# Masks and row maxima of attention scores: one subtraction and one minimum over four heads, in place of one fused instruction per head

## The edit

In place of four fused instructions (add the mask, negate, take the row minimum, one for each head) `masked` issues one subtraction, mask minus scores, over the four heads at once from PSUM into SBUF, waits for its semaphore, and then issues one minimum along the last axis over what it wrote. The masks change sign (`BIG` in place of `-BIG`). The reciprocals of the sums go through a helper with one semaphore in place of two; they are the same instructions in the same order.

```diff
--- before.py
+++ after.py
@@ -12,6 +12,7 @@
 
 
 
+import itertools
 from contextlib import ExitStack
 
 import concourse.bass as bass
@@ -321,7 +322,7 @@
             soft_ready = sem("soft_ready")
             hot_ready, picked_ready = sem("hot_ready"), sem("picked_ready")
             place_ready, list_row_ready = sem("place_ready"), sem("list_row_ready")
-            inv_ready, xinv_ready = sem("inv_ready"), sem("xinv_ready")
+            inv_ready, added = sem("inv_ready"), sem("added")
             place_step, norm1_step, norm2_step, rsqrt_step, route_step, weigh_step = (
                 sem(n) for n in ("place_step", "norm1_step", "norm2_step", "rsqrt_step", "route_step", "weigh_step"))
 
@@ -462,7 +463,7 @@
                     nc.gpsimd.affine_select(out=ident[:, :], in_=ident[:, :], compare_op=ALU.not_equal, fill=1.0,
                                             base=0, pattern=[[-1, P]], channel_multiplier=1).then_inc(consts, 1)
 
-                    nc.gpsimd.affine_select(out=causal[:, :], in_=causal[:, :], compare_op=ALU.is_ge, fill=-BIG,
+                    nc.gpsimd.affine_select(out=causal[:, :], in_=causal[:, :], compare_op=ALU.is_ge, fill=BIG,
                                             base=0, pattern=[[-1, P]], channel_multiplier=1).then_inc(consts, 1)
 
                     nc.gpsimd.affine_select(out=before_b[:, :], in_=before_b[:, :], compare_op=ALU.is_gt, fill=0.0,
@@ -744,26 +745,33 @@
                         weight_low(nc.vector.tensor_tensor, dve, n)
                     dve.wait_ge(consts, 21)
 
+                    additions = itertools.count(1)
+
                     def masked(dst, bank, bias, least):
 
-                        for h in range(GH):
-                            last = nc.vector.tensor_tensor_reduce(dst[:, h, :], bank[:, h * P:(h + 1) * P], bias[:, :], -1.0, float("inf"),
-                                                                  ALU.add, ALU.min, least[:, h:h + 1])
-                        return last
+                        nc.vector.tensor_tensor(dst[:, :, :], spread(bias[:, :], 1, GH), bank[:, :].rearrange("p (h k) -> p h k", h=GH),
+                                                ALU.subtract).then_inc(added, 1)
+                        dve.wait_ge(added, next(additions))
+                        return nc.vector.tensor_reduce(least[:, :], dst[:, :, :], AX.X, ALU.min)
+
+                    inversions = itertools.count(1)
+
+                    def inverse(dst, src):
+
+                        nc.vector.reciprocal(dst[:, :], src[:, :]).then_inc(inv_ready, 1)
+                        dve.wait_ge(inv_ready, next(inversions))
 
                     def normalise(t, s, between=None):
 
                         if t.live(0):
                             dve.wait_ge(exped, t.item(0) * NG + (s + 1))
-                            nc.vector.reciprocal(inv[:, :], total[s % 2][:, :]).then_inc(inv_ready, 1)
-                            dve.wait_ge(inv_ready, t.item(0) * NG + (s + 1))
+                            inverse(inv, total[s % 2])
                             nc.vector.tensor_tensor(prob[s % 2][:, :, :], prob[s % 2][:, :, :], spread(inv[:, :], 2, P), ALU.mult).then_inc(normed, 1)
                         if between:
                             between()
                         if t.live(2):
                             dve.wait_ge(xexped, t.item(2) * NG + (s + 1))
-                            nc.vector.reciprocal(xinv[:, :], xtotal[s % 2][:, :]).then_inc(xinv_ready, 1)
-                            dve.wait_ge(xinv_ready, t.item(2) * NG + (s + 1))
+                            inverse(xinv, xtotal[s % 2])
                             nc.vector.tensor_tensor(xprob[s % 2][:, :, :], xprob[s % 2][:, :, :], spread(xinv[:, :], 2, P), ALU.mult).then_inc(xnormed, 1)
 
                     def pair_products(t, s):
@@ -948,7 +956,7 @@
                                     last.then_inc(moved["xv"], 1)
                                 if t.live(1):
                                     dve.wait_ge(mask_in[t.two(1)], (t.pair(1) + 1) * 16)
-                                    nc.vector.tensor_scalar(xmask[t.two(1)][:, :], mask_s[t.two(1)][:, :], 0.0, -BIG,
+                                    nc.vector.tensor_scalar(xmask[t.two(1)][:, :], mask_s[t.two(1)][:, :], 0.0, BIG,
                                                             ALU.is_equal, ALU.mult).then_inc(xmask_ready, 1)
                                 place_tokens(t)
```

## The computation

```python
def attn(x_q, w_q, w_k, w_v, w_o):                 # H, DQK, DV = 16, 64, 64
    q = einsum('ntc,hdc->nhtd', x_q, w_q)          # k and v likewise
    a = einsum('nhtd,nhsd->nhts', q, k) / sqrt(64)
    a = where(causal_forbidden[None, None], -inf, a)
    a = softmax(a, axis=3)
    return einsum('nhts,nhsd->nthd', a, v).reshape(...) @ w_o

def xattn(q, k, v, mask, Wq, bq, ...):             # 16 heads of 16
    scores = einsum('bhqd,bhkd->bhqk', qh, kh) / sqrt(16)
    scores = where(mask[:, None, :, :] == 0, -1e9, scores)
    attn = softmax(scores, axis=-1)
    return einsum('bhqk,bhkd->bhqd', attn, vh)... @ Wo.T + bo

# x and ctx: 128 x 128 x 256; mask: 128 x 128 x 128 (int32), all float32 otherwise
x = layernorm(x + attn(x, ...))
x = layernorm(x + xattn(x, ctx, ctx, mask, ...))
x = layernorm(x + ffn(x, ...))     # two groups of 32 experts, top 2 of each, SwiGLU 256 -> 128 -> 256
```

## Baseline

| | |
|---|---|
| time, median of 3 | 5879.59 us (5872.15 to 5880.17) |
| profiled execution | 5872.9 us, span 5871.1 us |
| TensorE matmul (PE) busy | 5196.4 us, 89% |
| VectorE (DVE) busy | 4332.5 us, 74% |
| ScalarE (ACT) busy | 3414.8 us, 58% |
| GpSimd (POOL) busy | 2690.8 us, 46% |
| from 2000 to 3000 us: PE, DVE, ACT, POOL busy | 994.9, 850.5, 699.9, 391.4 us |
| granted TensorE clock from 2000 to 3000 us | 1.00 |
| masks, four instructions a group (L750), prob and xprob | 2 x 2048 instructions, mean 285 ns, 470.6 and 470.5 us busy |

### Profiler output for the unedited kernel

The page is one execution under the profiler, slowest core; times in us unless marked ns, Lnnn a source line. Parts: engine busy times, 40 slices in busy tenths (PEclk is TensorE's granted clock), DMA queues, the critical chain, the costliest instruction groups (busy, mean ns, idle before and its releaser), DMA issues. The chain is left out here.

```text
span 5871.1 us, 137121 instructions
## 1 busy us (share of the span) xinstructions
PE 5196.4 (89%) x35657; PEld 4111.2 (70%) x35658; DVE 4332.5 (74%) x21105; ACT 3414.8 (58%) x13128; POOL 2690.8 (46%) x2725
## 2 busy tenths in 40 slices
PE   7999999999999999999999999999489997777500
PEld 6888888888888888888888888887367765555300
DVE  5888888888888888888888888888463334444477
ACT  4677677676677767667667667767234443333212
POOL 3334343343434334343433434344345547777676
PEclk9999999999999999999999999999699999999855
DMA  2000000000000000000000000000345456776666
GB/s 84 21 20 19 22 18 21 21 19 19 19 23 18 21 21 19 20 18 23 19 19 21 19 20 18 23 19 15 113 155 143 141 172 199 206 207 202 188 207 192
DMA packets 355794, 402.94 MB, mean 69 GB/s; under 512 B 63283, under 2 KB 309046, under 8 KB 354742
## 3 DMA queue, kind: packets, MB, share of 16 engines
q1 hardware_dynamic: 263782, 229.82, 12.2%
q0 software_dynamic: 68864, 143.50, 9.7%
q10 hardware_dynamic: 22608, 23.08, 1.1%
HBM read 265.88 MB, written 130.29 MB: 67 GB/s over the span
## 5 line engine op out<-in xcount | busy, mean ns | idle before, releaser
L519 POOL DMA_INDIRECT list_d<-token,place x512 | 506.0, 988 | 1137.0 <-DVE place L846 1019.2
L487 POOL TENSOR_TENSOR yTl<-yT,yTh 128x256 fp32r<-128x256 f32 x512 | 407.4, 796 | 1028.0 <-DVE yTh L898 1025.3
L682 ACT ACTIVATE prob<-prob,negmax 128x128 f32<-128x128 f32 x2048 | 798.5, 394 | 118.9 <-DVE negmax L750 118.7
L682 ACT ACTIVATE xprob<-xprob,xnegmax 128x128 f32<-128x128 f32 x2048 | 793.4, 392 | 5.3 <-DVE xnegmax L750 5.3
L1112 POOL DMA_INDIRECT xg<-x_d,who x576 | 547.7, 951 | 420.9 <-DVE who L1294 188.7
L700 ACT COPY probT<-bank 128x512 f32<-128x512 f32 x512 | 300.8, 587 | 739.6 <-PE bank L631 739.6
L1182 PE MATMUL bank<-moe,xgT 128*128 x2304 | 630.2, 397 | 11.7 <-ACT xgT L1210 11.7
L1306 DVE COPY y<-bank 128x256 f32<-128x256 f32 x576 | 244.3, 424 | 509.8 <-PE bank L1198 483.8
L613 PE MATMUL bank<-kD,qT 128*128 128x256 f32 x2048 | 578.7, 405 | 0.0
L623 PE MATMUL bank<-xkD,xqT 128*128 128x512 f32 x1024 | 524.7, 594 | 2.6 <-DVE xnegmax L750 2.6
L760 DVE TENSOR_TENSOR prob<-prob,inv 128x512 f32<-128x512 f32 x512 | 505.5, 987 | 17.6
(11 more groups left out here) (231 smaller groups left out, 15281.9 us busy)
## 6 DMA issues: line engine op xcount, KB each, us to landing
y_d<-y SPq DMA_DIRECT2D x576, 128.0 KB
xT_s<-xT SPq DMA_DIRECT2D x128, 128.0 KB, 2.5
x<-x SPq DMA_DIRECT2D x128, 128.0 KB, 2.0
cT<-cT SPq DMA_DIRECT2D x128, 128.0 KB, 2.0
x_d<-x SPq DMA_DIRECT2D x128, 128.0 KB, 2.0
x2c<-x_d SPq DMA_DIRECT2D x128, 128.0 KB
acc_d<-acc SPq DMA_DIRECT2D x128, 128.0 KB
sum<-acc_d SPq DMA_DIRECT2D x128, 128.0 KB, 2.7
```

The costliest lines, as they stand in the source:

```text
L487: nc.gpsimd.tensor_tensor(yT_p[1][:, c, :], yT[:, c, :], yT_p[0][:, c, :].bitcast(F32), ALU.subtract).then_inc(y_split, 1)
L519: nc.gpsimd.indirect_dma_start(list_d[:, :], bass.IndirectOffsetOnAxis(ap=place[p][:, j:j + 1].bitcast(U32), axis=0), token[p][:, :], None ...
L682: last = nc.scalar.activation(dst[:, h, :], dst[:, h, :], ACT.Exp, bias=src_bias[:, h:h + 1], scale=-1.0, accum_out=acc[:, h:h + 1])
```

## Timing with the edit

New time over old: 1.0372, so slower.

| | before | after |
|---|---|---|
| time, median of 8 | 5875.11 us (5870.64 to 5880.17) | 6093.47 us (6086.26 to 6100.28) |
| ratio | | 1.0372, 95% interval 1.036 to 1.0383 |
| span of the profiled execution | 5871.1 us | 6089.9 us |

The change makes the kernel 3.7% slower, by 218 us. The prediction said 6100 us.

What follows compares the result with a forecast made beforehand. The prediction took VectorE's late handovers to a 99.5% busy TensorE in the first stage as the bound: about 1.75 us per item times 128 items, 224 us more than about 5880, so 6100 us, range 5970 to 6220.

Steps and rivals of the forecast that it cites:

- A group of four heads costs 0.48 us more: VectorE's masks, first stage: two passes of 0.68 us, about 1.33 us with wait and overlap, against 0.85: 0.48 us more.
- The first two steps' work goes nearly all into slack: VectorE's 1.5 us idle per item for ScalarE's exponentials swallows one step's 0.96 us and most of the step before.
- the sum: Added VectorE work reaching TensorE from the third and fourth steps: about 1.75 us per item, times 128 items, 224 us.
- TensorE's transposes wait for the third step's xprob once per item, 0.4 us: Before the change, TensorE's transposes already wait for the normalised cross probabilities, so VectorE has no wait ahead of them.
- The third and fourth steps' work reaches TensorE, less small slack: Both steps' 0.96 us reach TensorE at its transposes and query product, less small slack: about 1.75 us per item.
- The strongest way to the other side: TensorE's queue hides VectorE's delays, VectorE's 15% idle takes all 3.8 us; time stays at 5880 us; chance of same 0.06.
- my fear on the upper side: Reductions colliding with GpSimd's work in SBUF would cost more, up to some 6220 us; no chance of its own given.

## Afterwards

### Why the prediction was right, and which of its sizes were off

The main cause: the two passes keep VectorE busy for longer than the four fused instructions did, and in the third and fourth steps of an iteration VectorE's program has next to no wait that could take up the added work before it hands TensorE what it needs, the normalised cross probabilities (xprob) and the copies x1T and x2T. (The only wait ahead of these handovers was 0.2 us before the copy of x1T, in every second item.) TensorE, 99.5% busy before, stands idle in its place: per item its weight loads waited 0.68 us longer for xprob and 1.04 us longer ahead of the query product. With the two passes in those two steps alone the kernel took 6066.5 us against 5876.0, 190.5 of the 218 us; with them in the other two steps alone it took 5907.8. And with all four steps changed but the copies of x1T and x2T moved ahead of the cross-attention's masks, it took 5964.2 in place of 6093.5 us, with the same instructions on VectorE.

**A group of four heads costs 0.48 us more: right, 0.46.** From start to start 1.31 us, where four fused instructions took 0.85. The subtraction took 677 to 681 ns and the minimum 686, each a pass over 512 elements; the fused instruction did both in one pass, and four passes over 128 elements were cheaper than two over 512, fixed costs and all, since neighbours overlap (0.21 us from start to start, at 285 ns each). The Trainium skill, "VectorE: DVE Perf Modes", in its section on the TRN2 errata, gives (N + 151) / 0.96 ns for an fp32 `tensor_tensor`; for 512 elements that is an estimate of 691 ns. The trace agrees: the products of two SBUF operands took 691 ns at the least, 694 and 692 in the median, the subtractions with an operand in PSUM 677 to 681. The Trainium skill, on the same page in its perf-mode tier table, has `tensor_reduce` in its slowest mode, 1×, only; the trace agrees in that the reductions of 128 and of 512 elements took 276 and 686 ns, 1.07 ns for each further element.

**The first two steps' work goes nearly all into slack: direction right, size off.** Changed alone, they cost 31.8 us, 0.25 us per item, where the sum had nothing. VectorE's wait for the exponentials did swallow 0.87 us. What I had not seen is a handover ahead of that wait.

**TensorE's transposes wait for the third step's xprob once per item, 0.4 us: right in the mean, wrong in the place.** I had read 94 waits in 94 items as one place in the iteration. The kernel before has two places, both in every second item alone. (The items alternate in kind: the odd ones copy keys out of PSUM, the even ones queries.) These are weight loads of TensorE (start us, length us, wait in brackets):
```profile
2007.75 0.42 PEld L637 LDWEIGHTS bank<-ident,xprob 128*128 128x128 f32 x4 [0.41 <-DVE xprob L767]
...
2055.45 0.42 PEld L637 LDWEIGHTS bank<-ident,xprob 128*128 128x128 f32 x4 [0.28 <-DVE xprob L767]
```
The first stands in the fourth step of an odd item, for the third step's probabilities; the second in the second step of the next odd item, for the first step's, and that item waits again in its fourth step (2071.81 us, 0.51 us). The even item between them waits in neither, and doesn't with the third step changed either: there the third step's work reaches TensorE only at the query product, less slack. After the change the same two places read, now within one item, the second step's first:
```profile
2026.90 0.42 PEld L638 LDWEIGHTS bank<-ident,xprob 128*128 128x128 f32 x4 [0.75 <-DVE xprob L775]
...
2044.19 0.42 PEld L638 LDWEIGHTS bank<-ident,xprob 128*128 128x128 f32 x4 [1.34 <-DVE xprob L775]
```
So every second item lets the first step's delay through: 0.28 us of wait became 0.75, about 0.5 us in one item of two, 0.25 in the mean.

**The third and fourth steps' work reaches TensorE, less small slack: right in kind, the slack was mis-sized.** 1.49 of the added 1.84 us (4 groups at 0.46) arrive in the time. The slack was read from one item, an odd one, in which the query product started 0.14 us after the end of the copy of x1T. In the next item, an even one, it started 0.70 us after that end (copy from 2040.71 to 2041.13 us, product at 2041.83), and the copy itself had waited 0.17 us. With the new form in the fourth step alone the wait ahead of the query product grew to 1.29 us in odd items and only to 0.35 to 0.56 in even ones; with it in the third and fourth step, to 1.29 and 1.18. The even items' slack takes up a good half of one step's work in the mean, but little more when two steps come late: each step alone cost about 69 us, and both 190.

**The sum, 1.75 us per item and 224 us: 1.71 and 218.** That it came out so close is luck: two sizes erred in opposite directions, 0.25 us too little for the first two steps, some 0.26 too much for the last two.

**The strongest way to the other side, VectorE's idle time takes up all of it: fell.** Its idle time per item only went from 4.8 to 3.5 us ((3000 - 2548.7) / 94 and (3000 - 2686.9) / 89), though 3.7 us of work were added. VectorE's waits for the query product hardly changed (1.61 and 1.38 us per item), since VectorE itself hands over the copy that this product waits for. The opposite reading, that VectorE's total sets the time, fell as well: halves of equal work cost 32 and 190 us, and the run with both copies moved had VectorE busiest and was 129 us faster than the changed kernel.

**Left open.** With both copies moved the kernel still took 87 us more than before (5964.2 against 5877.2). TensorE's wait for xprob was 1.09 us per item in that run as in the changed kernel, 0.68 more than before, which would be 87 us; but the 0.18 us ahead of the query product were gone, so the two don't add up exactly, and no run took the wait for xprob away. Nor was the kernel before run with the copies moved, so a part of the 129 us may be a gain of the move alone. That GpSimd's work slowed the new passes was my fear on the upper side; the reductions show no such thing, 685 to 689 ns in all 512 of negmax and all 512 of xnegmax.

### What to carry to other kernels

Fewer instructions are not less time: price an instruction by its pass over the elements, and compare start to start, since short neighbours overlap. Added work on an engine that is 85% busy costs by where it stands: follow it to the next handover to the busiest engine, and ask whether that engine already waits there. When loop iterations alternate in kind, read at least two of them before calling a wait "once per iteration", and where work must be added, try to put the copy that another engine waits for ahead of it (here 129 of 218 us).

### What the runs showed of the hardware

- A dependent instruction of VectorE with a semaphore wait starts 0.71 us after a subtraction of 0.68 us, so 0.03 us behind its end; the independent one behind a reduction of 0.69 us starts 0.60 us after it, 0.09 us before its end. With the dependence and its wait, the start is therefore about 0.12 us later. The Trainium skill, "VectorE: DVE Perf Modes", in its section on the DRAIN, says that a read after write on this engine is not safe without a semaphore or another instruction between, and that a semaphore costs nothing extra, measured there on `tensor_copy`; in this kernel the trace shows the 0.12 us, and that decides here.
- The new reductions, 128 x 512 in SBUF, kept 685 to 689 ns beside GpSimd's work, also where one began while GpSimd's subtraction of 0.74 us was running (2002.83 us, GpSimd from 2002.28). The products of prob and inv over the same 128 x 512, two operands in SBUF, took 0.69 us alone and 1.23 us beside GpSimd's addition (2006.79 us, GpSimd from 2006.74); beside its indirect transfer of list_d one took 0.69 us (2022.79 us).
